# Layer-0 experts: row number and share copied out of the row buffer; node-type slots and 64 edge tiles moved into the edge sort

**Trace summary.** One profiled execution on the slowest core, in us unless ns is written; L12 is line 12 of the kernel. 1 busy time (PEld: TensorE's weight loads), 2 busy tenths in 40 slices (PEclk: granted clock), 3 DMA queues, 4 the chain that ended last, 5 costly groups with the idle time before them and its releaser, 6 DMA issues. The chain is left out here.

```text
span 3147.9 us, 40883 instructions
## 1 busy us (share of the span) xinstructions
PE 2244.2 (71%) x11566; PEld 1728.8 (55%) x11566; DVE 1899.5 (60%) x3798; ACT 1230.6 (39%) x3169; POOL 1767.2 (56%) x1702
## 2 busy tenths in 40 slices
PE   1597788888876217886599488887887979999100
PEld 0464566666654204554355266666665779999100
DVE  7753899999987302222455399999997631111536
ACT  0241566656553103332255355565653023333002
POOL 1026777777746564554233477777773037777232
PEclk9999888898987559998799798989898969999655
DMA  4624878888841222113577877887782023222213
GB/s 163 163 88 136 254 238 252 242 256 250 253 123 57 98 63 84 51 49 93 208 311 303 282 243 236 254 244 242 243 243 78 1 52 74 51 55 45 78 44 141
DMA packets 233371, 498.86 MB, mean 158 GB/s; under 512 B 60049, under 2 KB 115023, under 8 KB 228790
## 3 DMA queue, kind: packets, MB, share of 16 engines
q0 software_dynamic: 104528, 327.58, 33.6%
q1 hardware_dynamic: 126892, 166.68, 17.1%
q10 hardware_dynamic: 1744, 2.11, 0.2%
HBM read 374.01 MB, written 122.19 MB: 158 GB/s over the span
## 5 line engine op out<-in xcount | busy, mean ns | idle before, releaser
L884 POOL DMA_INDIRECT kv<-kvr_d,step_rel x440 | 473.5, 1076 | 152.6 <-issue 132.0
L884 POOL DMA_INDIRECT kv<-kv_d,step_src x440 | 474.8, 1079 | 145.8 <-issue 145.2
L993 PE MATMUL pm<-kv,pick 128*128 128x264 f32 (+1 forms) x1760 | 522.2, 447 | 4.9 <-issue 3.2
L980 PE MATMUL pq<-acc,hot 128*128 x1760 | 449.3, 401 | 50.0 <-ACT hot L915 38.8
L993 PEld LDWEIGHTS pm<-kv,pick 128*128 128x128 f32 x1760 | 363.1, 217 | 92.1 <-issue 20.8
L980 PEld LDWEIGHTS pq<-acc,hot 128*128 128x128 f32 x1760 | 350.3, 203 | 113.4 <-issue 59.2
L1050 DVE TENSOR_TENSOR prod<-pq,kv 128x1024 f32<-128x1024 f32 x220 | 268.6, 1221 | 78.5 <-issue 26.2
L2477 POOL DMA_INDIRECT rs<-gs_d,pair x256 | 259.9, 1015 | 83.8 <-issue 83.8
L1068 DVE TENSOR_TENSOR kv<-kv 128x512 f32<-128x512 f32 x440 | 283.2, 685 | 15.1 <-ACT kv L962 14.4
L922 ACT ACTIVATE gap<-iota,step_neg 128x128 f32<-128x128 f32 x880 | 278.4, 390 | 0.0
L1059 DVE TENSOR_REDUCE cs<-prod 128x32 f32<-128x1024 f32 (+1 forms) x220 | 266.8, 1213 | 0.3
(11 more groups left out here) (489 smaller groups left out, 4009.1 us busy)
## 6 DMA issues: line engine op xcount, KB each, us to landing
loc<-loc_d SPq DMA_DIRECT2D x220, 256.0 KB, 4.8
y_d<-y SPq DMA_DIRECT2D x100, 128.0 KB
ybuf<-y_d SPq DMA_DIRECT2D x5, 2560.0 KB, 9.8
tab<-tab_d SPq DMA_DIRECT2D x336, 32.2 KB
row<-low_d SPq DMA_DIRECT2D x32, 256.0 KB, 3.3
w<-in_W SPq DMA_DIRECT2D x2, 4096.0 KB
xs_d<-bare POOLq DMA_DIRECT2D x1, 7482.0 KB, 32.3
xs<-xs_d SPq DMA_DIRECT2D x56, 129.0 KB, 2.1
```

The source lines that it names most:

```text
L884: g.indirect_dma_start(kv[:, s % (RG * Q), 0:2 * D], None, kv_d, bass.IndirectOffsetOnAxis(idx_all[:, s:s + 1], 0), bounds_check=last_row, ...
L980: ins = pe.matmul(pq[n % 2][:, r * D:(r + 1) * D], hot[:, n % 2, r * P:(r + 1) * P], flat[:, W0:][:, bass.ds(node[0][n % 4 * 2 + r // 2], ...
L993: ins = pe.matmul(pm[n % 3][:, 0:W], pick[:, m % 2, 2 * i + r, :], kv[:, s, D:D + W], start=(r == 0), stop=(r == 1))
```

**Starting point.**

- time, median of 3: 3147.08 us (3146.26 to 3157.28)
- profiled execution: 3149.64 us, span 3147.9 us
- TensorE matmul busy: 2244.2 us (71%)
- VectorE busy: 1899.5 us (60%)
- ScalarE busy: 1230.6 us (39%)
- GpSimd busy: 1767.2 us (56%)
- mean granted TensorE clock: 0.861 of full speed
- DMA: 498.86 MB, mean 158 GB/s

**Computes.**

```python
x = x + L0_gnn(layernorm(x), src, dst, ...)            # 8 heads, softmax over the edges of a destination
x = x + L0_ffn(layernorm(x), ...)                      # 8 experts, top 2 by logits, 256 -> 512 -> 256
x = x + L1_gnn(layernorm(x), ..., node_type_4, edge_type_8, src, dst)   # weights by node type and relation
x = x + L1_ffn(layernorm(x), ..., edge_index)          # 4 experts; gates from a GAT over 32,768 other edges

# L0_ffn
top_vals, top_idx = jax.lax.top_k(logits, 2); w = softmax(top_vals)
for e in range(8):
    h = gelu(xn @ W1[e] + b1[e]); y = y + (h @ W2[e] + b2[e]) * w_full[..., e, None]
# L1_gnn: x @ W[node_type] for keys, values and queries, then per-relation products
# L1_ffn: scores = segment softmax and sums of a GAT over edge_index, then
for ei in range(4):
    out = out + g[..., None] * (gelu(x @ W1[ei] + b1[ei]) @ W2[ei] + b2[ei])
```

**Patch.**

1. In the experts, VectorE copies the row number and the share of each tile into tiles of their own. The load of a row buffer now waits for the transposes of its last tile and for those copies, no longer for the scatter of its output.
2. The slots by node type, with their count on TensorE, and the 25 scatters of node numbers move from the dispatch and the experts into the sort.
3. The first two edge tiles of each block of eight, 64 in all, are scattered within the sort. The other 192 are spread as 56 in the first projection, 40 after the first attention, none in routing (24 before), one for each expert tile (two before), one for each of the 28 tiles of the second projection (none before) and 12 after the second attention (20 before).
4. In the sort, the stores that prepare buffers in DRAM are issued by ScalarE's queue and not by GpSimd's, that of the row numbers halfway through the loop.
5. In the last layer, groups 2, 3 and 4 of the expert outputs get buffers of their own; 2 and 3 are loaded in the stage before the last, 4 at the start of the last.

```diff
-SCAT = (56, 100, 124, 236)
+BT = 8
+EARLY = 2
+REST = [t for t in range(GT) if t % BT >= EARLY]
+SCAT = (56, 96, 152, 180)
 XT = (2 * N + 8 * (P - 1)) // P
...
+                sp.dma_start(ntype[:, :], io["ntype_t"]).then_inc(s_nt, 16)
...
-                g.wait_ge(s_bare, 1)
                 g.iota(spare[:, :], [[P, XT + 2]], base=2 * NP, channel_multiplier=1).then_inc(s_bare, 1)
                 g.iota(trash[:, :], [[P, XT1 + 1]], base=NP, channel_multiplier=1).then_inc(s_bare, 1)
-                g.dma_start(k.xs_d.rearrange("(j p) f -> p j f", p=P), bc(bare[:, :].unsqueeze(1), (P, XT + 2, D + 2))
-                            ).then_inc(s_bared, 16)
-                g.wait_ge(s_bared, 16)
-                g.wait_ge(s_bare, 2)
-                g.dma_start(k.xs_d.rearrange("(j p) f -> p j f", p=P)[:, :, D:D + 1].bitcast(I32), spare[:, :].unsqueeze(2),
-                            allow_slow_non_contiguous=True).then_inc(s_bared, 16)
-                g.wait_ge(s_zero, 1)
-                g.dma_start(k.x_d[NP:].rearrange("(j p) f -> p j f", p=P), bc(zero[:, 0:D].unsqueeze(1), (P, XT1, D))
-                            ).then_inc(s_bared, 16)
-                g.dma_start(k.q_d[N:NP], zero[0:NP - N, 0:D]).then_inc(s_bared, 16)
-                for half in range(2):
-                    g.dma_start(k.kvr_d.rearrange("(n r) d -> n (r d)", r=8)[N:NP, half * 8 * D:(half + 1) * 8 * D],
-                                zero[0:NP - N, 0:8 * D]).then_inc(s_bared, 16)
-                g.wait_ge(s_bare, 3)
-                g.dma_start(k.nid_d.rearrange("(j p) f -> p j f", p=P), trash[:, :].unsqueeze(2),
-                            allow_slow_non_contiguous=True).then_inc(s_bared, 16)
-                g.wait_ge(s_bared, 112)
+                g.iota(ids1[:, :], [[P, NT]], base=0, channel_multiplier=1).then_inc(s_ids, 1)
+                g.wait_ge(s_ids, 1)
+                g.wait_ge(s_trash, 16)
+                for n in range(NB):
+                    g.wait_ge(s_place, 2 * n + 2)
+                    for t in range(n * BT, n * BT + EARLY):
+                        g.indirect_dma_start(k.sort_d, bass.IndirectOffsetOnAxis(k.gplace[:, t:t + 1], 0), k.gpair[:, t, :],
+                                             None, bounds_check=GE - 1, oob_is_err=True).then_inc(s_sorted, 16)
+                    t = n - 4
+                    if t == 0:
+                        g.wait_ge(s_tslot, 1)
+                    if 0 <= t < NT:
+                        g.indirect_dma_start(k.nid_d, bass.IndirectOffsetOnAxis(tslot_i[:, t:t + 1], 0), ids1[:, t:t + 1],
+                                             None, bounds_check=(XT1 + 1) * P - 1, oob_is_err=True).then_inc(s_idd, 16)
+                g.wait_ge(s_idd, 16 * NT)
+                g.wait_ge(s_sorted, 16 * EARLY * NB)
...
+                pe.wait_ge(s_const, 5)
+                pe.wait_ge(s_typ, 1)
+                rows = typ[:, :, :].rearrange("p t x -> p (t x)")
+                pe.matmul(pL[0][:, 0:NT * T1], before[:, :], rows, start=True, stop=True)
+                pe.matmul(pL[0][:, 128:128 + NT * T1], ones[:, :], rows, start=True, stop=True).then_inc(s_tcnt, 1)
...
+                a.wait_ge(s_zero, 1)
+                a.wait_ge(s_bare, 3)
+                a.dma_start(k.nid_d.rearrange("(j p) f -> p j f", p=P), trash[:, :].unsqueeze(2),
+                            allow_slow_non_contiguous=True).then_inc(s_trash, 16)
+                a.dma_start(k.x_d[NP:].rearrange("(j p) f -> p j f", p=P), bc(zero[:, 0:D].unsqueeze(1), (P, XT1, D))
+                            ).then_inc(s_bared, 16)
+                a.dma_start(k.q_d[N:NP], zero[0:NP - N, 0:D]).then_inc(s_bared, 16)
+                for half in range(2):
+                    a.dma_start(k.kvr_d.rearrange("(n r) d -> n (r d)", r=8)[N:NP, half * 8 * D:(half + 1) * 8 * D],
+                                zero[0:NP - N, 0:8 * D]).then_inc(s_bared, 16)
+                a.dma_start(k.xs_d.rearrange("(j p) f -> p j f", p=P), bc(bare[:, :].unsqueeze(1), (P, XT + 2, D + 2))
+                            ).then_inc(s_xsd, 16)
...
+                    if n == NB // 2:
+                        a.wait_ge(s_xsd, 16)
+                        a.dma_start(k.xs_d.rearrange("(j p) f -> p j f", p=P)[:, :, D:D + 1].bitcast(I32),
+                                    spare[:, :].unsqueeze(2), allow_slow_non_contiguous=True).then_inc(s_xsd, 16)
+                a.wait_ge(s_xsd, 32)
+                a.wait_ge(s_bared, 64)
...
+                e.wait_ge(s_nt, 16)
+                done(e.tensor_scalar(real[:, :], k.pcol[:, :], float(N - (NT - 1) * P), None, ALU.is_lt))
+                done(e.tensor_copy(kind[:, :], ntype[:, :]))
+                done(e.tensor_tensor(typ[:, :, :], bc(k.iota[:, 0:T1].unsqueeze(1), (P, NT, T1)),
+                                     bc(kind[:, :].unsqueeze(2), (P, NT, T1)), ALU.is_equal))
+                done(e.tensor_scalar(typ[:, NT - 1, :], typ[:, NT - 1, :], real[:, 0:1], None, ALU.mult))
+                e.sem_inc(s_typ, 1)
...
+                def type_slots():
+                    done(e.tensor_scalar(tiles[:, :], k.iota[0:1, 0:32], float(P), None, ALU.mult))
+                    done(e.memset(tgoes[:, :, :], 1.0))
+                    done(e.memset(tgoes[:, :, 0:1], 0.0))
+                    done(e.tensor_scalar(tspare[:, :], k.pcol[:, :], float(XT1 * P), None, ALU.add))
+                    done(e.scalar_tensor_tensor(tspare[:, :], real[:, :], 0.0, tspare[:, :], ALU.is_equal, ALU.mult))
+                    done(e.tensor_tensor_scan(flat(tupto), flat(tgoes), flat(ttot), 0.0, ALU.mult, ALU.add))
+                    done(e.tensor_scalar(tfull[:, :], tupto[:, :, NT - 1], float(P - 1), None, ALU.add))
+                    done(e.tensor_copy(tfull_i[:, :], tfull[:, :]))
+                    done(e.tensor_scalar(tfull_i[:, :], tfull_i[:, :], -P, None, ALU.bitwise_and))
+                    done(e.tensor_copy(tfull[:, :], tfull_i[:, :]))
+                    done(e.tensor_tensor_scan(tbase[:, :], ones[:, 0:T1], tfull[:, :], 0.0, ALU.mult, ALU.add))
+                    done(e.tensor_tensor(tbase[:, :], tbase[:, :], tfull[:, :], ALU.subtract))
+                    done(e.tensor_tensor(tupto[:, :, :], tupto[:, :, :], ttot[:, :, :], ALU.subtract))
+                    done(e.tensor_tensor(tupto[:, :, :], tupto[:, :, :], bc(tbase[:, :].unsqueeze(2), (P, T1, NT)), ALU.add))
+                    done(e.tensor_tensor(tslot[:, :, :], tin[:, :, :],
+                                         tupto[:, :, :].rearrange("p x t -> p t x"), ALU.add))
+                    done(e.tensor_tensor(tslot[:, :, :], typ[:, :, :], tslot[:, :, :], ALU.mult))
+                    done(e.tensor_reduce(tplace[:, :], tslot[:, :, :], AX, ALU.add))
+                    done(e.tensor_tensor(tplace[:, NT - 1:NT], tplace[:, NT - 1:NT], tspare[:, :], ALU.add))
+                    done(e.tensor_copy(tslot_i[:, :], tplace[:, :]))
+                    e.sem_inc(s_tslot, 1)
+                    done(e.tensor_tensor(tlater[:, :, :], bc(tiles[:, 0:32].unsqueeze(1), (1, T1 - 1, 32)),
+                                         bc(tbase[0:1, 1:T1].unsqueeze(2), (1, T1 - 1, 32)), ALU.is_ge))
+                    done(e.tensor_reduce(tof_f[:, :], tlater[:, :, :].rearrange("p x j -> p j x"), AX, ALU.add))
+                    done(e.tensor_copy(k.of_type[:, :], tof_f[:, :]))
+
+                e.wait_ge(s_tcnt, 1)
+                done(e.tensor_copy(tin[:, :, :], pL[0][:, 0:NT * T1].rearrange("p (t x) -> p t x", x=T1)))
+                done(e.tensor_copy(ttot[:, :, :], pL[0][:, 128:128 + NT * T1].rearrange("p (t x) -> p x t", x=T1)))
                 for n in range(NB + 1):
+                    if n == 3:
+                        type_slots()
...
-        for t in range(lo, hi):
+        for t in REST[lo:hi]:
...
-            scatter_edges(k, block, SCAT[1], SCAT[2])
...
-                done(e.tensor_copy(kind[:, :], ntype[:, :]))
-                done(e.tensor_tensor(typ[:, :, :], bc(k.iota[:, 0:T1].unsqueeze(1), (P, NT, T1)),
-                                     bc(kind[:, :].unsqueeze(2), (P, NT, T1)), ALU.is_equal))
-                done(e.tensor_scalar(typ[:, NT - 1, :], typ[:, NT - 1, :], real[:, 0:1], None, ALU.mult))
-                e.sem_inc(s_typ, 1)
...
-                e.wait_ge(s_tcnt, 1)
...
                     if j >= XB:
-                        sp.wait_ge(s_put[j % XB], 16 * (j // XB))
+                        sp.wait_ge(s_tr, j - XB + 1)
+                        sp.wait_ge(s_tag, 2 * (j - XB + 1))
                     sp.dma_start(xs[:, j % XB, :], k.xs_d[j * P:(j + 1) * P, :]).then_inc(s_xs[j % XB], 16)
...
-                sp.wait_ge(s_ids, 16 * NT)
...
-                edge = SCAT[2]
-                for t in range(NT):
-                    g.indirect_dma_start(k.nid_d, bass.IndirectOffsetOnAxis(tslot_i[:, t:t + 1], 0), ids1[:, t:t + 1], None,
-                                         bounds_check=(XT1 + 1) * P - 1, oob_is_err=True).then_inc(s_ids, 16)
```

(99 more changed lines are left out.)

52 lines of the change are left out of this document (13 added, 39 removed).

**Effect.** Run time went down by 1.6%.

| | before | changed |
|---|---|---|
| median | 3151.4 us (3146.26 to 3157.28, 4 runs) | 3101.52 us (3100.28 to 3104.4, 4 runs) |
| ratio | | 0.9843, 95% interval 0.9827 to 0.9859 |
| profiled span | 3147.9 us | 3100.1 us |
| mean granted TensorE clock | 0.861 | 0.854 |

What follows compares the result with a forecast made beforehand. It took TensorE as the engine to beat in the layer-0 experts, yet not kept fed. 55 + 17 + 3 - 14 - 2 = 59 us off 3147 gave 3088 us, 8 in 10 between 3055 and 3118.

Steps and rivals of the forecast that it cites:

- the gain in the experts: Layer-0 experts: nearly all settled TensorE gaps and 25 of 38 idle us of the start come back, about 55 us.
- the cost in the sort: Sort: a tail of some 5 us plus about 9 us for type slots and row-number store, 14 us lost.
- the last stage: End of the kernel: VectorE waits 19.7 us for expert outputs; loading all groups ahead takes 17 us off.
- the row buffer's reload no longer waits for the output scatter: Layer-0 experts: the row load goes once its tile is transposed, not after GpSimd's scatter; part of the 55 us.
- 8 us for hand-offs: Layer-0 experts: of 38 us of settled gaps, some 8 us remain lost to hand-offs.
- 25 us at the start: Start of the layer-0 experts: 25 of the 38 idle us of TensorE come back.
- a tail of 5 us behind the loop: Sort: 89 indirect scatters at 0.97 us are 86 us beside a loop of about 90 us, leaving some 5 us.
- the last two at 9 us: Sort: about thirty short dependent VectorE operations for type slots, and the row-number store beside row loads, add about 9 us.
- a slow case: Scatters and stores stretch the sort by 60 us, experts gain under 45: about 3165 us; chance of slower 0.03.
- The small terms: Shorter edge scatters in routing and after the second attention give 3 us; those in the second projection cost 2 us.

**Why the prediction was right, and which of its steps were wrong.**

The total came out inside the stated range: 3102 us, forecast 3088. The direction was forecast for the right reason, but that the size came so near is luck: the gain in the experts was 41 us larger than forecast and the cost in the sort 44 us larger, and the two misses cancelled. A third term, the last stage, missed by 8 us.

**What made the kernel faster: the row buffer's reload no longer waits for the output scatter.** The forecast named this step and its direction rightly. From the first row load to the last output scatter the layer-0 experts went from 338.7 to 243.1 us. With that wait alone put back they took 312.6 us, and the kernel 3183.6 us, 0.9% slower than before the change.

**The size of that gain was wrong: 55 us forecast, 95.6 measured.** The forecast took the idle share of TensorE in a settled window, 5.8 of 40 us, for what could come back, less 8 us for hand-offs, and 25 us at the start. Measured from the issue of one output scatter to the next, a tile took 5.30 us from the fifth on and now takes 4.09 us: 61 us over 51 tiles. The windows of these tiles, before and after:

```profile
1206.00:1477.00 271.00, 222.08 (x906) 147.50 (x906) 75.44 (x152) 94.83 (x300) 149.26 (x154) 0.99 0.19 50
```

```profile
1227.00:1436.00 209.00, 205.67 (x902) 144.71 (x900) 80.31 (x252) 91.29 (x299) 100.30 (x103) 1.00 0.22 63
```

TensorE's idle time fell from 48.9 to 3.3 us, and its busy time, for the same tiles, from 222.1 to 205.7 us. So the idle time came back nearly whole, with no hand-offs left to pay, and the counted busy time was no floor. The matmuls with the second weight kept their mean (381 and 379 ns), those with the first went from 616 to 593 ns and the transposes from 301 to 273 ns; the rest of the 16.4 us would be records that overlap more where matmuls follow closely, which is argued. How much of the 16.4 us is due to the gaps, and how much to the granted clock (0.99 and 1.00), was not isolated. The start gave 34 us: first row load to fifth scatter took 68.5 us and takes 34.4.

**The emptier GpSimd queue was worth less than the reload.** With the old reload and the new queue the experts took 312.6 us against 338.7, so 26 us came from there, 23.5 of them ahead of the fifth output scatter, where the 25 node-number scatters had stood. These had held up loads there too: in the kernel before, the first transposes followed the first row load by 11.1 us, in the changed kernel by 4.9 us and with the old wait put back by 4.4 us. In the five microseconds from that load on the DMA engines were no less busy before (share 1.22, changed 0.91), at a quarter of the rate:

```profile
1138.00:1143.00 5.00, 0.00 (x0) 0.00 (x0) 0.00 (x0) 0.00 (x0) 3.89 (x4) 0.50 1.22 77
```

```profile
1192.70:1197.70 5.00, 0.12 (x1) 0.12 (x2) 0.00 (x0) 0.00 (x0) 0.00 (x0) 0.50 0.91 311
```

One edge scatter less for each tile gave little. With the new reload and two edge scatters for each tile the experts took 244.5 us, a difference of 1.4 us that is no more than the spread, as three issues 1.28 us apart fit into a 4.09 us tile.

**The cost in the sort was wrong: 14 us forecast, 57.9 measured.** The step that failed is that the added scatters were priced as GpSimd time alone, at 0.97 us each, which left a tail of 5 us behind the loop. Two things were left out.

First, an issue takes GpSimd 0.98 us, but the next follows only 1.28 us after it, so 89 of them are 114 us and not 86:

```profile
222.18 0.98 POOL L474 DMA_INDIRECT sort_d<-gpair,gplace  x1 [0.31 <-issue]
223.47 0.98 POOL L474 DMA_INDIRECT sort_d<-gpair,gplace  x1 [0.30 <-issue]
224.75 0.98 POOL L480 DMA_INDIRECT nid_d<-ids,tslot_i  x1 [0.31 <-issue]
```

The first came at 124 us, when the first block was placed, and the next stage's first row follows some 20 us after the last. With the second thing, told next, out of the way (the words of the node-number scatters written 512 bytes apart) the stage still lasted to 264.2 us.

Second, the 25 scatters of node numbers hold up what else the DMA engines move. They write single words into one packed table. While they ran, VectorE waited 58.6 us (8.0 before) for the broadcast rows that the sort loads for each of its 32 blocks, and 59.1 us with no edge scatter in the sort at all. With them taken out and the 64 edge scatters left in, the waits were 9.1 us and the first row of the next stage came at 234.9 us instead of 274.8 (216.9 before). With them left in but their words 512 bytes apart, the waits were 7.9 us. So of the 57.9 us lost, 39.9 hang on these 25 scatters, through either limit: packed words alone, without edge scatters, hold the stage to 270.5 us; the full queue alone holds it to 264.2. The other 18 us stayed with the edge scatters, the type slots and the store of row numbers, of which the forecast took the last two at 9 us: 5 us of the 18 lie in the loop and 13 us behind it, from the last comparison to the first row of the next stage, where edge scatters still run. That store by itself is one block of about 8 us where blocks take 2.6 (both kernels show it in which the node numbers were spaced or taken out of the sort); with the row loads late, one run without it in the loop gave no gain that can be seen. The rest of the 18 us was not divided further.

The windows show the hold-up. One 10 us window of the sort before the change, then one of the changed kernel:

```profile
160.00:170.00 10.00, 9.97 (x195) 8.46 (x194) 7.15 (x23) 6.32 (x14) 0.00 (x0) 1.00 0.38 112
```

```profile
230.00:240.00 10.00, 6.94 (x121) 5.83 (x119) 3.76 (x12) 4.08 (x8) 6.70 (x7) 0.83 1.00 35
```

The DMA engines are taken for the whole window (share 1.00) and move 35 GB/s; before they were taken for 0.38 of it and moved 112. A share that rises while the rate falls says that transfers stand and wait. It is not so in every window of the loop: from 160 to 170 us the changed kernel has a share of 0.25.

The Trainium skill, on the page "DMA: Bandwidth & Descriptors", section "Specifications", says that transfers under 512 bytes are read, modified and written. The edge and the node-number scatters are both under that size, and size alone does not separate them: edge scatters of 8 bytes and spaced words of 4 bytes left the row loads on time (waits of 9.1 and 7.9 us), packed words of 4 bytes did not (58.6 us). How the transfers come to wait on the packed words was not looked into.

The forecast also had a slow case: a sort 60 us longer with a gain under 45 us in the experts would make about 3165 us. With the other terms of its own sum that comes to 3144 us (3147 + 60 + 2 - 45 - 17 - 3), which is not slower than before. The sort did take 57.9 us more; the larger gain in the experts paid for it.

**The last stage: 17 us forecast, 9.4 measured.** The 19.7 us of waits for loads went away, as forecast. But an addition of VectorE beside one of GpSimd took 3.1 us instead of 0.47, and these, which had been apart in part while loads were awaited, now fall together: eight such additions instead of five and a part of a sixth. ScalarE is not the cause: beside ScalarE alone an addition took 0.48 us, and beside GpSimd 3.1 us with or without ScalarE. The additions went from 58.2 to 45.1 us, and what stands between the last store of expert outputs and them, where two groups are now loaded, took 3.8 us longer. The Trainium skill, on the page "SBUF — State Buffer", section "Who interferes with whom", says that a VectorE instruction with two inputs in SBUF contends with a GpSimd instruction that reads SBUF. The durations agree with it (3.1 and 0.47 us); no run here took GpSimd's additions away.

**The small terms were not tested.** All that lies between these stages, with the edge scatters taken from routing and added to the second projection, came out 0.7 us shorter (-3.2 and +2.5 us in the cut of the spans); 3 us less for the scatters and 2 us more for the projection were forecast, 1 us less in sum. But these two stretches spread by 5 and 7 us over the profiles of runs that do not differ there (916.8 to 921.5 and 1444.3 to 1451.7 us), so the agreement shows little.

**What to carry to other kernels.**

Let a buffer go when its last reader in the fast loop is done: two one-column copies, 0.14 us each, freed the row buffer from a store's round trip and were worth 69.5 us here. Work that is moved "into the idle time" of a queue has to be priced by the distance between issues (1.28 us here, not 0.98) and by what its transfers do to those the loop there waits for; look at the DMA share beside the GB/s. And when two large terms of a forecast miss in opposite directions, the total proves neither: cut both traces at common events before believing it.

**What the runs showed of the hardware that was not expected.**

Indirect scatters of 128 single words into a packed table slowed other transfers in three stages. In the sort they slowed the broadcast row loads, whose 2 KB packets took up to 6.4 us with a median of 84 ns. In routing they slowed a weight load, which fell from 336 to 383 GB/s to 137 to 146 GB/s, while 8-byte edge scatters left it at 356 to 358 GB/s. In the kernel before, they ran beside the first row loads of the experts, at 77 GB/s where the changed kernel had 311. With the same words 512 bytes apart the row loads of the sort were on time.

A weighted addition of two SBUF tiles on VectorE (128x256 f32) took 3.1 us beside a GpSimd addition of 2.9 us, and 0.47 us otherwise.
